# Row maxima turned by VectorE instead of TensorE, with a reordered first projection

### What does this kernel compute?

```python
x = L0_attn_hidden_states                      # (2, 512, 512): B=2, S=512, E=512, H=32 heads of D=16
xn = _layernorm(x, axis=-1)
# attention of layer 0
qkv = xn @ qkv_w + qkv_b                       # q, k, v: (2, 512, 32, 16)
q = _rope(q, cos, sin)
k = _rope(k, cos, sin)
scores = jnp.einsum('bqhd,bkhd->bhqk', q, k) * scale
scores = scores + (1.0 - causal) * MASK_VAL
probs = jax.nn.softmax(scores, axis=-1)
s = jnp.einsum('bhqk,bkhd->bqhd', probs, v).reshape(b, s, e) @ out_w + out_b
g = _silu(_L0_ffn_ref(xn, W_gate, W_up, W_down))
x = x + s * g
# layer 1 follows: LayerNorm, a recurrent mixer of depth 4, an FFN with ternary weights
```

### What does the change do?

The maxima's split moves from GpSimd to VectorE, their turning from TensorE to VectorE (32x32 blocks, four instructions for a pair), and ScalarE copies four rows, the high and low parts of both heads, to each head of the pair; the keys' extra rows are four, with -1 at the head's own two and 0 at the other two. The stacks grow from 50 to 52 rows. The slot table no longer reserves time for the turning and its threshold goes from 230 to 215. In the first LayerNorm VectorE adds epsilon, and ScalarE centres and scales the last tile of rows; TensorE's warm-up starts after a first small part of the fill of V and has 15 products instead of 10; the first projection does its two passes over the high parts of all four chunks first and then the four over the low parts.

```diff
-HEAD_ROWS = ROWS + 2
+HEAD_ROWS = ROWS + 4
...
-    held = [43 * (score_in(s) is not None) + 33 * (prob_in(s) is not None) + 22 * (max_in(s) is not None) + 53 * (ctx_in(s) is not None)
+    held = [43 * (score_in(s) is not None) + 33 * (prob_in(s) is not None) + 53 * (ctx_in(s) is not None)
...
-        while len(at) < TRIPLES and (room >= triple / 2 and at.count(s) < 3 or held[s] + triple * at.count(s) < 230):
+        while len(at) < TRIPLES and (room >= triple / 2 and at.count(s) < 3 or held[s] + triple * at.count(s) < 215):
...
-WARM = 10
+WARM = 15
...
+    max_rows = sb("max_rows", [32, S], f32)
...
-    max_cols = sb("max_cols", [P, 2, NT, 34], f32r)
+    max_cols = sb("max_cols", [P, NT, 32], f32r)
...
-            nc.gpsimd.memset(V[:, :, :], 1.0).then_inc(ones_set, 1)
+            nc.gpsimd.memset(V[:, 0, 0:P], 1.0).then_inc(ones_set, 1)
+            nc.gpsimd.memset(V[:, 0, P:], 1.0).then_inc(ones_set, 1)
+            nc.gpsimd.memset(V[:, 1:, :], 1.0).then_inc(ones_set, 1)
...
-            def join_maxima(b, j):
...
-                hi, lo = (max_cols[:, j % 2, :, x:34:32] for x in range(2))
-                nc.gpsimd.tensor_scalar(hi, maxima, 1.0, 0.0, ALU.mult, ALU.add).then_inc(max_hi, 1)
-                pool.wait_ge(max_hi, PAIRS * b + j + 1)
-                nc.gpsimd.tensor_tensor(lo, maxima, F32(hi), ALU.subtract).then_inc(max_ready, 1)
...
-            def max_turn(b, j):
-                pe.wait_ge(max_ready, PAIRS * b + j + 1)
...
-                for qt in range(NT):
-                    m = nc.tensor.matmul(turn_bank(n)[0:34, qt * P:(qt + 1) * P], max_cols[:, j % 2, qt, :], ident_r[:, :], start=True, stop=True)
-                m.then_inc(turned, 1)
...
+            def first_job():
+
+                wh, wl = unit(0, 0)
+                pe.wait_ge(unit_ready, 1)
+                for kc in range(KC):
+                    c = slice(kc * P, (kc + 1) * P)
+                    pe.wait_ge(xh_ready, kc + 1)
+                    nc.tensor.matmul(first_ps[0], wh[:, c], xn_hi[:, kc, :], start=kc == 0, stop=False)
+                    nc.tensor.matmul(first_ps[0], wl[:, c], xn_hi[:, kc, :], start=False, stop=False)
+                for kc in range(KC):
+                    n0 = norm_use(0, kc)
+                    pe.wait_ge(*turn_released(n0))
+                    m = nc.tensor.matmul(first_ps[0], wh[:, kc * P:(kc + 1) * P], xn_lo[:, kc, :], start=False, stop=kc == KC - 1)
+                m.then_inc(proj_done, 1)
...
                         if x in (0, 2):
-                            pe.wait_ge(*copied(b, ("max", 2 * g + x // 2)))
+                            pe.wait_ge(max_stored, PAIRS * b + 2 * g + x // 2 + 1)
...
-                    if max_in(s) is not None:
-                        max_turn(b, max_in(s))
...
             def max_out(b, j):
 
-                n, g = use(b, ("max", j)), GROUPS * b + j // 2
-                act.wait_ge(turned, n + 1)
+                n, g = PAIRS * b + j, GROUPS * b + j // 2
+                act.wait_ge(max_turned, n + 1)
                 for hh in range(2):
-                    m = nc.scalar.activation(q_st[g % 3][64 * hh:64 * hh + 2, j % 2, :], turn_bank(n)[32 * hh:32 * hh + 2, :], ACT.Copy)
-                m.then_inc(turn_done(n), 1)
+                    m = nc.scalar.activation(q_st[g % 3][64 * hh:64 * hh + 4, j % 2, :], max_rows[0:4, :], ACT.Copy)
+                m.then_inc(max_stored, 1)
...
+            act.wait_ge(mean_ready, 1)
+            nc.scalar.activation(xn_first[:, NT - 1, :], X[:, NT - 1, :], ACT.Identity, bias=mean_neg[:, :]).then_inc(last_centred, 1)
+            split_hi(0)
+            act.wait_ge(last_centred, 1)
+            act.wait_ge(rstd_ready, 2)
+            nc.scalar.activation(xn_first[:, NT - 1, :], xn_first[:, NT - 1, :], ACT.Copy, scale=rstd[:, NT - 1:NT]).then_inc(last_scaled, 1)
...
+            def round_maxima(b, j):
+
+                n = PAIRS * b + j
+                maxima = row_max[:, j % 2, :].rearrange("p (t h) -> p t h", t=NT)
+                hi = max_cols[:, :, 0:4:2]
+                dve.wait_ge(part_ready, TASKS * b + PARTS * (j // 2) + (3, 5)[j % 2])
+                if n == 0:
+                    dve.wait_ge(cols_set, 1)
+                else:
+                    dve.wait_ge(max_turned, n)
+                nc.vector.tensor_copy(hi, maxima).then_inc(max_hi, 1)
+
+            def rest_of_maxima(b, j):
+
+                n = PAIRS * b + j
+                maxima = row_max[:, j % 2, :].rearrange("p (t h) -> p t h", t=NT)
+                hi, lo = (max_cols[:, :, x:4:2] for x in range(2))
+                dve.wait_ge(max_hi, n + 1)
+                nc.vector.tensor_tensor(lo, maxima, F32(hi), ALU.subtract).then_inc(max_ready, 1)
+
+            def turn_maxima(b, j):
+
+                n = PAIRS * b + j
+                dve.wait_ge(max_ready, n + 1)
+                if n:
+                    dve.wait_ge(max_stored, n)
+                for r in range(NT):
+
+                    m = nc.vector.transpose(max_rows[:, :].rearrange("p (t r i) -> p r t i", t=NT, r=4)[:, r], F32(max_cols[32 * r:32 * r + 32, :, :]))
+                m.then_inc(max_turned, 1)
...
             for t in range(NT):
                 first_stats(t)
-            for t in range(NT):
+                if t % 2:
+                    pair = slice(t - 1, t + 1)
+                    dve.wait_ge(mv_ready, t + 1)
+                    nc.vector.tensor_scalar(var_eps0[:, pair], mean_var[:, pair, 1], EPS, None, ALU.add).then_inc(eps_added, 1)
+            nc.vector.tensor_scalar(mean_neg[:, :], mean_var[:, NT - 1, 0:1], -1.0, None, ALU.mult).then_inc(mean_ready, 1)
+            for t in range(NT - 1):
                 first_rows(t)
             norm_lo(0)
-            dve.wait_ge(ident_in, 16)
-            nc.vector.tensor_copy(ident_r[:, :], ident[:, :]).then_inc(ident_rounded, 1)
...
                 for s in range(SLOTS):
                     if score_in(s):
                         row_maxima(b, s)
+                        g, x = score_in(s)
+                        if x in (2, 4):
+                            round_maxima(b, 2 * g + x // 4)
+                    if max_in(s) is not None:
+                        turn_maxima(b, max_in(s))
...
+                    if max_in(s + 1) is not None:
+                        rest_of_maxima(b, max_in(s + 1))
...
-    edges = np.zeros((2, KC, 8, 2, S), np.float32)
-    edges[1] = -1.0
+    edges = np.zeros((2, KC, 8, 4, S), np.float32)
+    for hh in range(2):
+        edges[1, :, hh::2, 2 * hh:2 * hh + 2] = -1.0
```

More of the change, by code:

```diff
@@ L213, in turn_order @@
             at["ctx", ctx_in(s)] = len(at)
-        if max_in(s) is not None:
-            at["max", max_in(s)] = len(at)
         for kc in turns_in(s):
@@ L333, in program @@
     ident = sb("ident", [P, P], f32)
-    ident_r = sb("ident_r", [P, P], f32r)
     centre_m = sb("centre_m", [P, P], f32)
@@ L339, in program @@
     rope_sin = sb("rope_sin", [P, S], f32)
-    at[0] += E * 4
+    max_rows = sb("max_rows", [32, S], f32)
     out_bias = sb("out_bias", [P, E], f32)
@@ L402, in program @@
     rinv = sb("rinv", [P, 16], f32)
+    mean_neg = sb("mean_neg", [P, 1], f32)
     var_eps = sb("var_eps", [P, 8], f32)
@@ L484, in program @@
     ident_in = sem("ident_in")
-    ident_rounded = sem("ident_rounded")
     v_used = sem("v_used")
@@ L498, in program @@
     eps_added = sem("eps_added")
+    mean_ready = sem("mean_ready")
+    last_centred = sem("last_centred")
+    last_scaled = sem("last_scaled")
     rstd_ready = sem("rstd_ready")
@@ L520, in program @@
     max_ready = sem("max_ready")
+    max_turned = sem("max_turned")
+    max_stored = sem("max_stored")
     scoreT_done = sem("scoreT_done")
@@ L650, in written @@
     def written(b, t, c, x):
-        return rows_d[b][t][c][:, 2 + D * x:2 + D * x + D, :].rearrange("h d s -> d h s")
+        return rows_d[b][t][c][:, 4 + D * x:4 + D * x + D, :].rearrange("h d s -> d h s")
     def hi_by_act(n):
@@ L736, in write_edges @@
                 for t in range(2):
-                    sp.dma_start(rows_d[b][t][:, :, 0:2, :], A["edges"][t]).then_inc(edges_in, 16)
+                    sp.dma_start(rows_d[b][t][:, :, 0:4, :], A["edges"][t]).then_inc(edges_in, 16)
             for b in range(B):
@@ L896, in _ @@
                 pair = slice(2 * x, 2 * x + 2)
-                pool.wait_ge(mv_ready, 2 * x + 2)
-                nc.gpsimd.tensor_scalar(var_eps0[:, pair], mean_var[:, pair, 1], EPS, 1.0, ALU.add, ALU.mult).then_inc(eps_added, 1)
                 pool.wait_ge(eps_added, x + 1)
@@ L904, in _ @@
                     if b == 0 and u == 0:
-                        pool.wait_ge(xn_ready, NT)
+                        pool.wait_ge(xn_ready, NT - 1)
                     split(u0 + u)
                     if b == 0 and u == 1:
-                        nc.gpsimd.memset(F32(max_cols[:, :, :, :]), 0.0).then_inc(cols_set, 1)
+                        nc.gpsimd.memset(F32(max_cols[:, :, :]), 0.0).then_inc(cols_set, 1)
```

(20 more changed lines are left out.)

### What did one profiled run look like?

The page is one execution under the profiler, slowest core; times in us unless marked ns, Lnnn a source line. Parts: engine busy times, 40 slices in busy tenths (PEclk is TensorE's granted clock), DMA queues, the critical chain, the costliest instruction groups (busy, mean ns, idle before and its releaser), DMA issues.

```text
span 610.0 us, 9847 instructions
## 1 busy us (share of the span) xinstructions
PE 590.7 (97%) x3368; PEld 424.7 (70%) x3368; DVE 383.0 (63%) x912; ACT 290.2 (48%) x448; POOL 386.2 (63%) x598
## 2 busy tenths in 40 slices
PE   6999999999999999999999999999999999999996
PEld 5876666666677887666666666788887676767664
DVE  5986778666427489877786663366985261516257
ACT  3625777556734622276766566354122453232432
POOL 6896956656435578878575555348979594821363
PEclk9999999999999999999999999999999999999999
DMA  9788776654512237658577554942600000000002
GB/s 302 236 303 251 208 212 189 195 139 103 145 54 87 87 103 220 210 165 250 148 216 223 154 160 130 353 157 95 238 5 1 1 0 2 0 1 1 0 30 109
DMA packets 60369, 83.63 MB, mean 137 GB/s; under 512 B 17936, under 2 KB 26768, under 8 KB 60320
## 3 DMA queue, kind: packets, MB, share of 16 engines
q1 hardware_dynamic: 57968, 75.02, 41.2%
q10 hardware_dynamic: 2352, 8.00, 3.4%
HBM read 65.17 MB, written 26.99 MB: 151 GB/s over the span
## 4 chain that ended last, share of the span: by engine, by line
PE 79%; DMA 5%; DVE 3%; issue 3%; POOL 3%; ACT 3%; SPq 2%; POOLq 0%; ACTq 0%; DVEq 0%
PE proj_ps L1004 9%; PE proj_ps L1006 7%; PE proj_ps L1005 7%; PE ctx_ps L1161 5%; PE score_ps L1034 4%; PE proj_ps L1209 4%; PE proj_ps L1210 3%; PE scoreT_ps L1043 3%; PE score_ps L1004 2%; PE score_ps L1006 2%; PE score_ps L1005 2%; PE scoreT_ps L1004 2%; PE scoreT_ps L1006 2%; PE scoreT_ps L1005 2%; PE ctx_ps L1209 2%
## 5 line engine op out<-in xcount | busy, mean ns | idle before, releaser
L821 POOL TENSOR_TENSOR w_lo<-raw,w_hi 128x512 fp32r<-128x512 f32 x98 | 132.3, 1355 | 64.7 <-ACT w_hi L1374 59.2
L1555 DVE CUSTOM_DVE_ANT_0 score_ps<-score_ps,causal 128x512 f32<-128x512 f32 (+3 forms) x256 | 118.9, 522 | 60.7 <-PE score_ps L1034 60.5
L1423 ACT ACTIVATE probs_T<-scoreT_ps 128x1024 f32<-128x1024 f32 x80 | 82.2, 1027 | 46.1 <-PE scoreT_ps L1043 45.0
L1004 PE MATMUL proj_ps<-xn_hi,w_hi 128*128 128x512 f32 x224 | 96.8, 432 | 1.6 <-ACT by_sin L1352 1.2
L1006 PE MATMUL proj_ps<-xn_lo,w_hi 128*128 128x512 f32 x224 | 88.5, 395 | 0.0
L1005 PE MATMUL proj_ps<-xn_hi,w_lo 128*128 128x512 f32 x224 | 88.5, 395 | 0.0
L852 POOL TENSOR_SCALAR_AFFINE_SELECT probs_T<-probs_T 128x256 f32<-128x256 f32 x128 | 55.5, 457 | 14.2 <-ACT probs_T L1423 14.1
L1004 PEld LDWEIGHTS proj_ps<-xn_hi,w_hi 128*128 128x128 f32 x224 | 42.0, 188 | 26.6 <-issue 14.4
L1333 ACT ACTIVATE q_st<-one_turn_ps 2x512 fp32r<-2x512 f32 x64 | 37.5, 587 | 32.5 <-PE one_turn_ps L1020 32.1
L979 POOL TENSOR_TENSOR hsL<-hidden_T,hsH 128x256 fp32r<-128x256 f32 x44 | 37.6, 872 | 23.4 <-ACT hsH L1495 22.9
L1006 PEld LDWEIGHTS proj_ps<-xn_lo,w_hi 128*128 128x128 f32 x224 | 42.2, 188 | 10.0
(11 more groups left out here) (317 smaller groups left out, 1348.6 us busy)
## 6 DMA issues: line engine op xcount, KB each, us to landing
raw<-w SPq DMA_DIRECT2D x98, 256.0 KB, 2.8
rows<-rows_hi SPq DMA_DIRECT2D x32, 256.0 KB, 3.8
arranged<-tern SPq DMA_DIRECT2D x96, 85.0 KB
q_st<-rows SPq DMA_DIRECT2D x32, 200.0 KB
k_st<-rows SPq DMA_DIRECT2D x32, 200.0 KB
rows<-rows_lo SPq DMA_DIRECT2D x16, 256.0 KB, 4.3
gate_w<-arranged ACTq DMA_DIRECT2D x4, 704.0 KB, 7.2
up_w<-arranged ACTq DMA_DIRECT2D x4, 704.0 KB, 8.3
```

Of the source, the lines that this page charges most:

```text
L821: nc.gpsimd.tensor_tensor(w_lo[n % SPLIT][:, :], raw[n % RAW][:, :], F32(w_hi[n % SPLIT][:, :]), ALU.subtract).then_inc(unit_ready, 1)
L1004: nc.tensor.matmul(acc, lh, rh, start=first, stop=False)
L1423: nc.scalar.activation(probs_T[g % 2][x][:, :, :], scoreT_ps[:, :, :], ACT.Exp, scale=0.25).then_inc(probs_ready, 1)
L1555: m = nc.vector.tensor_tensor_reduce(out=block, in0=block, in1=causal[:, S - w:], scale=1.0, scalar=-3e38, op0=ALU.add, op1=ALU.max, accum ...
```

### How long did it take before?

| | |
|---|---|
| time, median of 3 runs | 612.33 us (611.82 to 612.88) |
| profiled execution: time, span of the trace | 611.91 us, 610.0 us |
| TensorE (PE) busy | 590.7 us, 97% |
| VectorE (DVE) busy | 383.0 us, 63% |
| ScalarE (ACT) busy | 290.2 us, 48% |
| GpSimd (POOL) busy | 386.2 us, 63% |
| shares of the chain that ended last | PE 79%, DMA 5%, DVE 3%, issue 3%, POOL 3%, ACT 3% |
| granted TensorE clock | full, over the whole span |

### Faster or slower?

The kernel now needs 0.52% more time.

The kernel became slower: 615.80 us median of 8 runs (613.31 to 616.47) against 612.14 us (8 runs, 611.82 to 612.88) of the kernel before, a ratio of 1.0052, 95% interval 1.0040 to 1.0063. The profiled execution has a span of 614.5 us at the full granted clock, against 610.0.

The account below looks back on a forecast made before the run. The prediction took TensorE to bound the kernel where the change acts. Gains of about 14.5 us, less 4 us for TensorE waiting on VectorE, led from 612.14 us to a forecast of 602 us, range 597 to 608.

Parts of the forecast that it names:

- TensorE bounds the attention, so what is taken off it shortens the time, as long as no other engine falls behind.: Attention, 100 to 150 us: TensorE busy 48.79 of 50 us, VectorE 35.09, so work taken off TensorE shortens the time.
- 32 turnings of 0.33 us and 2.7 us of waits ahead of them leave TensorE, 13.3 us.: TensorE in attention: 32 turnings of 0.33 us, about 10.6 us, and 2.7 us waiting for VectorE's bank release go away.
- The start gives 1 to 2 us, of which some is lost to waiting for the stacks.: First LayerNorm, warm-up and first projection: 1 to 2 us gained, some turning into waiting for the first stacks.
- VectorE gets 1.2 us for a pair, 38 us in all.: VectorE in attention: two small instructions and four turnings add about 1.2 us a pair, some 38 us in all.
- VectorE's lateness costs TensorE 4 us.: Crowded attention slots: TensorE waits for VectorE's in-order list of row maxima and FFN steps, charged 4 us of the gain.
- VectorE will be busy 45 of 50 us.: Attention window of 50 us: VectorE goes from 35 to about 43 us busy, 45 once the slots shrink.
- The strongest way to the other side: VectorE limits every slot, TensorE waits 30 us against a gain of 14.5, about 620 us.: Attention: TensorE waits 0.25 us in each of 80 slots, 0.3 us more per turning; about 620 us; slower overall 0.08.
- Two more rows in the stacks cost nothing.: Stacks in attention: two more rows were charged nothing.

### Why was the prediction wrong?

The prediction was 602 us (597 to 608), faster with a chance of 0.88; measured were 615.8 us, slower. Its terms, one by one:

- *TensorE bounds the attention, so what is taken off it shortens the time, as long as no other engine falls behind.* The first half was right for the kernel before (48.79 of 50 us busy). The condition is what failed: after the change TensorE was busy 46.23 of the same 50 us and VectorE 45.72.
- *32 turnings of 0.33 us and 2.7 us of waits ahead of them leave TensorE, 13.3 us.* Borne out, near enough. With the split of the maxima back on GpSimd and three of the four VectorE turnings of each pair left out, the kernel took 599.4 us against 611.6 us before, 12.2 us of gain, although VectorE still did 0.3 us of the change's work for each pair; TensorE's busy time there was 11.2 us less than before. In the full change it was only 7.0 us less; where the other 4.2 us went was not found.
- *The start gives 1 to 2 us, of which some is lost to waiting for the stacks.* Too high: all was lost. The start alone, put into the kernel before, took 612.2 us against 611.6; TensorE's first projection began 1.8 us earlier and its wait for the first stacks' load was 2.9 us instead of 0.8.
- *VectorE gets 1.2 us for a pair, 38 us in all.* Too low. The four turnings took 1.24 us for a pair, as much as the whole estimate, and the two small instructions, for which 0.2 us a pair was left, 22.9 us for 32 pairs, 0.7 a pair (0.32 and 0.40 us on average where their median is 0.20 and 0.29). The instructions last 61.2 us in all, and VectorE's busy time rose by 52.5 us.
- *VectorE's lateness costs TensorE 4 us.* This is the step that turned the sign. It cost about 16: the kernel with most of VectorE's new work taken off took 599.4 us, the full change 615.8 (15.7 us by their ratios to the kernel before). TensorE's waits for VectorE in the trace of the full change, 16.1 us that were not there before, say about the same. What was wrong was to think that at nine tenths busy an engine is late only now and then. VectorE runs a list in order, and in it stand two things that TensorE waits for, the row maxima and the steps that free the projection banks. In one slot of the full change the four turnings and the division of the context stood ahead of the next maxima, which began 1.30 us after their scores instead of 0.54, and TensorE stood 0.73 us.
- *VectorE will be busy 45 of 50 us.* 45.72 was found, and this is luck in part. The forecast added 8 us of new work and let the slots shrink; the new instructions took 13.1 us of that stretch, and the slots grew, so that less of VectorE's other work fell into it.
- *The strongest way to the other side: VectorE limits every slot, TensorE waits 30 us against a gain of 14.5, about 620 us.* This was the mechanism that came, at half its size, with 8% for slower in all. Its sum was wrong as well: 612.3 - 14.5 + 30 is 628 us, not 620, so 620 lay nearer to the measured 615.8 than its own terms come out.
- *Two more rows in the stacks cost nothing.* No run isolates them. Scores took 369 ns on average against 371 before.

**The main cause.** The change took turnings and their waits, 13.3 us, from TensorE and gave VectorE 52.5 us of busy time, in the same slots and ahead of the instructions that TensorE waits for. Leaving out three of the four turning instructions of each pair, with every wait and hand-off kept, brought the time from 615.8 to 603.6 us; putting the split back on GpSimd brought 611.5, and both together 599.4. The new table of slots was not the cause: with the old one the kernel took 615.3 us.

How much of the 16 us is the length of VectorE's work and how much its place in the list was not separated, nor what part reached TensorE by way of ScalarE, which stood 43.8 us for the turned rows (TensorE's waits behind VectorE's waits for ScalarE there were 1.5 us). The kernel before, with the same four turnings added for each pair and their results unused, took 628.6 us against 611.6 with VectorE at only 38.6 of 50 us, so work at a bad place can cost as much without a full engine, though there it passed through a wait that the full change doesn't have. A kernel with the turnings at another place in VectorE's list was not tried. A kernel with one turning instruction over 128 partitions in place of four over 32 was not tried.

### What carries over to other kernels?

Moving work off the limiting engine is worth its time there only if the receiving engine has room in the same slots, and room is to be counted against the hand-offs: at nine tenths busy, in order, with two kinds of hand-off to TensorE in its list, VectorE cost about 16 us where TensorE's work and waits had shrunk by 13.3. Price the receiver by the instruction that will run, as many times as it will run, not by a neighbour of the same width, and give small instructions the price of the waits they meet. A thing to try, which no run here tested, is to put work that nobody waits for at once behind what somebody waits for: here the maxima of a pair are turned two slots before TensorE first uses them.

### What did the runs show of the hardware?

**A turning of 32 partitions took VectorE nearly as long as a pass over 128.** A 32x128 turning in fp32 took 299 ns (294 to 305), and four ran in 1.24 us, where a pass of row maxima over 128 partitions and 128 columns took 331 ns and started 0.25 us after its neighbour. TensorE did the same turning with four products in 0.33 us. The Trainium skill, "VectorE: DVE Perf Modes", section "The three transpose paths", gives 311 ns for VectorE and 390 ns for TensorE for 128x128 in bf16, VectorE's in 32x32 blocks. For a quarter of that tile, the 32x128 piece in fp32, the trace shows nearly the same 299 ns. A 128x128 tile in fp32 at the page's 311 ns would be, as an estimate by that page, a quarter of the four turnings' time; but the page's blocks are turned each for itself, so the rows of the four pieces would not lie together as the four instructions lay them. No run here shows either.

**Small VectorE instructions stood behind GpSimd.** Over eight columns the two instructions of the split took from 0.15 to 1.25 us. The timeline of the kernel after shows a long one beside what GpSimd did:

```profile
50.99 1.27 POOL L825 TENSOR_TENSOR w_lo<-raw,w_hi 128x512 fp32r<-128x512 f32 x1
...
51.15 1.13 DVE L1565 CAST max_cols<-row_max 128x8 fp32r<-128x8 f32 x1
...
52.32 0.17 DVE L1573 TENSOR_TENSOR max_cols<-row_max,max_cols 128x8 fp32r<-128x8 f32 x1
```

The rounding of eight columns began while GpSimd was in a subtraction and ended at 52.28 us, when that ended (52.26). The next one, with GpSimd free, took 0.17 us. The same was seen at 100.31 us, where a rounding of 1.06 us ended with a GpSimd subtraction that had begun at 100.07. Over the whole trace each of the twelve that took more than 0.5 us ended within 0.04 us of a GpSimd instruction that had begun before it, and 0.15 to 0.17 us is what they took where GpSimd did nothing. The Trainium skill, "SBUF — State Buffer", section "SBUF: two separate sides", says that a VectorE instruction in a two-port mode or with two inputs from SBUF and a GpSimd instruction share one pair of ports, which the first comer holds for its whole instruction while the other is blocked. The trace agrees in these places. The turnings never stretched (294 to 305 ns over 128 of them), though GpSimd was at work during nearly all of them.

**The granted clock fell behind some long waits of TensorE.** With the split on GpSimd, TensorE stood 1.57 us for a mask until 102.40 us, and the granted clock was at the lower of its two levels, 1.2 GHz instead of 2.4, from 103.1 to 106.5 us. With unused turnings added to the kernel before, it stood 1.47 us until 358.93 and 1.46 us until 375.82, and the clock was at the lower level from about 360.4 to 363.6 and from 377.4 to 380.6 us. Other waits of this length in the same traces had no such stretch behind them.
